# Picking one expert's result: masked products summed on two engines, or predicated copies on one

## The chip, the cores and the metric

The kernel runs on one core of one Trainium2 chip. Five engines work on it in parallel, each through its own queue in the order written: PE (TensorE, matrix multiplications and transposes), DVE (VectorE), ACT (ScalarE), POOL (GpSimd) and SP (SyncE, which only issues transfers here). They meet only at semaphores. The metric is the device time of one execution in microseconds (us).

## The reference, cut to what matters

There are two layers over x of shape (8, 512, 128), each of the form x = x + s * silu(g), where s comes from an attention and g from a mixture of experts, both of the normalised x. The change touches the second layer's mixture, in which each token takes the result of one expert of eight, and nothing is weighted:

```python
xn = _layernorm(x)
h = relu(xn @ W1 + b1)
logits = h @ W2 + b2
sel = argmax(softmax(logits))
out = 0
for e in range(8):
    mask = (sel == e)
    out = out + ((xn * mask) @ expert_W[e] + expert_b[e]) * mask
```

The first layer has nine small two-layer networks per token (eight experts, of which the two best are weighted, and a shared one).

## The kernel before, in words

The eight sequences of 512 tokens (called c, tokens in 4 tiles t of 128) pass one after another through a pipeline of three parts. Functions whose name begins with a_ are the first layer's attention and gate, those with m_ its nine networks, those with l_ the whole second layer. Round i (`iteration(i)`, i = 1 to 6) does the networks of sequence i, the second layer of sequence i-1 and the attention of sequence i+1. `head()` does what comes ahead of round 1, `tail()` the networks of sequence 7 and the second layer of sequences 6 and 7. Each engine has its own head, iteration and tail: lists of calls written out by hand. Nothing else sets the order.

Matrices are used in two parts, a high part in the fast fp32r format and the remainder (`split`, `stack`), so a product of 512 columns is three or four matmuls. All PSUM banks are in use. The two banks `UP` hold the first matmuls of the nine networks (`m_up`) and, between them in time, the results of the experts of the second layer (`l_expert`): for each tile of 128 tokens all eight experts are computed, four of them (4 x 128 = 512 columns) in one bank and four in the other, in eight calls `l_expert(c, 0)` to `l_expert(c, 7)`.

How the one result of eight is picked: `l_top8` and `l_topi` find the index of the largest logit, `l_mask` turns it into a mask of eight 0/1 values, `l_prod(c, n)` (DVE) multiplies the bank of call n by four of them into SBUF, and `l_sum(c, t)` (POOL) adds the eight products in three steps of 512, 256 and 128 columns into `sel1`. `l_gate` (ACT) takes the silu of it, `l_sg` (DVE) multiplies with the attention's result, and `l_fin` (POOL) adds to x. A bank of `UP` is free for the next call once its product is made.

Other names that are used below: `m_scale` makes act_c on DVE, `m_low` makes act_l on POOL, `l_total`, `l_recip`, `l_softmax` are the softmax of q and k (qk_sum, qk_rs, qk), `m_pT` (pT) and `m_x1` (xs) end a sequence's first layer, `l_stats`, `l_aggr`, `l_rstd`, `l_norm` (st, mv, rs, xn) normalise it for the second, `l_ctx`, `l_dinv`, `l_attm`, `l_attT` (ctxn, dinv, att, attT) end the attention. `late_parts` prepares the second layer's weights on DVE, at the end of head.

Of the kernel before, what the change touches and what calls it, by code (L numbers as in the profile page):

```python
# [45 lines left out]
def build_program(nc, x, consts, sels, w_pr, w_up, w_dn, w_pj, b_dn, vecs, rows, w_qkv, w_ex, w_p1, w_r1, w_r2, out):  # L46
    with ExitStack() as ctx:
# [28 lines left out]
        wr2 = sb("wr2", [F1 + 1, 2 * E])  # L76
# [43 lines left out]
        mask = sb("mask", [P, NT, E])  # L120
        prod = [sb(f"prod{i}", [P, 2, NT, C]) for i in range(2)]
        sum4 = [sb(f"sum4{i}", [P, NT, C]) for i in range(2)]
        sum2 = [sb(f"sum2{i}", [P, 2, C]) for i in range(2)]
# [33 lines left out]
        s_rows_zero = sem("s_rows_zero")  # L157
        s_bn0 = sem("s_bn0")
# [82 lines left out]
        s_prod = sem("s_prod")  # L241
        s_sum4 = sem("s_sum4")
        s_sum2 = sem("s_sum2")
# [21 lines left out]
        def _(sp):  # L265
# [10 lines left out]
            sp.dma_start(xs[:, 1:B].rearrange("p b t d -> p (b t) d"), x_dram(x, 1, B - 1)).then_inc(s_x_in, 16)  # L276
# [13 lines left out]
        def _(pe):  # L290
# [124 lines left out]
            def l_hid(c):  # L415
                pe.wait_ge(s_l1_ready, 1)
# [7 lines left out]
            def l_qkv(c, t):  # L424
                if t == 0:
                    pe.wait_ge(s_xl1, c + 1)
                if t == 1:
                    pe.wait_ge(s_mask, c + 1)
# [9 lines left out]
            def l_logits(c):  # L438
                pe.wait_ge(s_hT, c + 1)
                for t in range(NT):  # L440
                    last = mm(L1[:, t * 2 * E:(t + 1) * 2 * E], hT[:, t * P:(t + 1) * P], wr2[:, :])
                last.then_inc(s_lg, 1)
# [24 lines left out]
            def l_expert(c, n):  # L467
                t, half = n // 2, n % 2
                if n < 2:
                    pe.wait_ge(s_silu, after_next(c) * EX)  # L470
                    pe.wait_ge(s_l1_ready, 1)
# [4 lines left out]
                h = slice(half * 4 * C, (half + 1) * 4 * C)  # L476
                o = UP[n % 2][:, :]
                mm(o, ones_s[:, :], row_s[:, R_EXP + half * 4 * C:R_EXP + (half + 1) * 4 * C], stop=False)
# [455 lines left out]
        def _(dve):  # L934
# [227 lines left out]
            def l_top8(c):  # L1162
                dve.wait_ge(s_lg, c + 1)
                passed()
                for t in range(NT):
                    last = v.max(top8b[:, t, :], L1[:, t * 2 * E:t * 2 * E + E])
                last.then_inc(s_top8b, 1)

            def l_topi(c):
                dve.wait_ge(s_top8b, c + 1)  # L1170
                passed()
                for t in range(NT):
                    last = v.max_index(topib[:, t, :], top8b[:, t, :], L1[:, t * 2 * E:t * 2 * E + E])
                last.then_inc(s_topib, 1)

            def l_mask(c):
                dve.wait_ge(s_topib, c + 1)
                if positive(c):
                    dve.wait_ge(s_mask, c)
                v.tensor_tensor(mask[:, :, :], L1[:, 0:NT * 2 * E].rearrange("p (t u e) -> p t u e", t=NT, u=2)[:, :, 1, :],  # L1180
                                topib[:, :, 0:1].broadcast_to([P, NT, E]), ALU.is_equal).then_inc(s_mask, 1)

            def l_prod(c, n):
                t, half = n // 2, n % 2
                dve.wait_ge(s_ex, c * 2 * NT + n + 1)
                if n == 0:
                    dve.wait_ge(s_mask, c + 1)
                if half == 0:
                    if t >= 2:
                        if positive(c * NT + t - 1):  # L1190
                            dve.wait_ge(s_sum4, c * NT + t - 1)
                    else:
                        if positive(c * NT):
                            dve.wait_ge(s_sum4, c * NT)
# [41 lines left out]

            def late_parts():

                dve.wait_ge(s_late_in, 16 * 6)
                stack(row_s[0:2, :], row_r, row, cst[0:2, C_M2:C_M2 + 1])  # L1240
                v.memset(vv[:, :, C:C + 1], 1.0)
                v.memset(hT[F1:F1 + 1, :], 1.0)
                split(wqkv_h, wqkv_l, wqkv)
                split(wr1_h, wr1_l, wr1)
                split(wex_h, wex_l, wex).then_inc(s_l1_ready, 1)

            def head():
# [11 lines left out]
                a_onehot(0)  # L1259
                a_ohs(0)  # L1260
# [3 lines left out]
                a_aggr(1)  # L1264
                m_scale(0, 1)
# [25 lines left out]
            def iteration(i):  # L1291
# [17 lines left out]
                l_prod(i - 1, 0)  # L1309
# [8 lines left out]
                l_prod(i - 1, 1)  # L1318
# [4 lines left out]
                l_prod(i - 1, 2)  # L1323
                l_softmax(i - 1)
                a_onehot(i + 1)
                l_prod(i - 1, 3)
# [3 lines left out]
                l_prod(i - 1, 4)  # L1330
# [4 lines left out]
                l_prod(i - 1, 5)  # L1335
# [3 lines left out]
                l_prod(i - 1, 6)  # L1339
                l_prod(i - 1, 7)  # L1340
# [5 lines left out]
            def tail():  # L1346
# [5 lines left out]
                l_mask(B - 2)  # L1352
# [4 lines left out]
                l_max(B - 2, 1)  # L1357
                l_subtract(B - 2, 1)
                m_scale(B - 1, 6)
                l_prod(B - 2, 0)  # L1360
# [21 lines left out]
                l_prod(B - 2, 6)  # L1382
# [287 lines left out]
```

## Time and profile before

| | us |
|---|---|
| median of 3 runs (355.54 to 357.74) | 355.97 |
| the profiled execution, its own time | 353.62 |
| its span in the trace | 351.8 |
| PE busy / DVE / ACT / POOL | 309.7 / 258.4 / 192.9 / 234.4 |

The span is what the trace covers, the 1.8 us between it and the execution's own time lie around it. Busy PE time contains overlaps of matmuls in its pipeline, so 88% is less than full use of it, but small gaps don't show in it either. In the timelines a row has start, duration, engine, line, operation, output and inputs, shape, how many instructions of the kind were merged, and in brackets the engine's idle time before it and what ended that.

### The profile page before, as it was taken

What the parts mean: (1) busy time and instruction counts of PE and PEld (TensorE: products, weight loads), DVE (VectorE), ACT (ScalarE), POOL (GpSimd) and SP (SyncE); (2) the same over time, 40 slices, a digit from 0 to 9 for tenths busy, and PEclk for the clock granted to TensorE, in tenths of its full rate; (3) what the DMA queues carried; (4) which work ended last, traced back from release to release, by engine and by line L of the source; (5) the groups of instructions that cost most, each with busy time, mean ns of one, the idle gap of its engine ahead of it and who ended that gap; (6) DMA issues with size and microseconds to landing.
All of it is one profiled execution on the core that took longest, in us unless ns stands there. A gap on an engine that the chain in (4) does not pass through costs nothing.

```text
span 351.8 us, 5748 instructions
## 1 busy us (share of the span) xinstructions
PE 309.7 (88%) x1658; PEld 248.6 (71%) x1658; DVE 258.4 (73%) x810; ACT 192.9 (55%) x339; POOL 234.4 (67%) x287
## 2 busy tenths in 40 slices
PE   1889639999899989999899989999899989996972
PEld 0557428888688777888688777877788868874651
DVE  3647975688768986698768877698668875797682
ACT  3698516854478427953577427942685437821420
POOL 7239623388747986488657985498648975695194
PEclk9999967999999999999999999999999999999999
DMA  7900000000010001000000001000100001000011
GB/s 237 287 0 1 2 1 1 3 0 2 0 31 2 1 0 33 0 3 0 9 24 1 0 3 30 0 3 3 30 1 2 1 0 32 0 0 4 0 30 30
DMA packets 7284, 7.06 MB, mean 20 GB/s; under 512 B 812, under 2 KB 5828, under 8 KB 7254
## 3 DMA queue, kind: packets, MB, share of 16 engines
q1 hardware_dynamic: 7254, 6.71, 6.5%
q8 instruction: 13, 0.21, 0.3%
q14 instruction: 17, 0.14, 0.1%
HBM read 4.61 MB, written 2.10 MB: 19 GB/s over the span
## 4 chain that ended last, share of the span: by engine, by line
PE 47%; POOL 25%; DVE 10%; issue 10%; ACT 5%; POOLq 1%; DMA 0%; DVEq 0%; ACTq 0%
PE bank L293 43%; POOL sum L1491 8%; POOL sum L1496 7%; PE bank L303 4%; DVE xn L961 3%; POOL rs L1436 2%; POOL act_l L1483 2%; POOL sel L1501 2%; ACT act_s L730 1%; DVE prod L1195 1%; ACT act_h L677 1%; DVE row_s L1217 1%; POOL ohw L1462 1%; DVE act_c L1060 1%; POOL comb L1468 1%
## 5 line engine op out<-in xcount | busy, mean ns | idle before, releaser
L1483 POOL TENSOR_TENSOR act_l<-act_c,act_h 128x512 fp32r<-128x512 f32 x64 | 83.8, 1322 | 45.2 <-ACT act_h L677 44.6
L1060 DVE TENSOR_TENSOR act_c<-act_s,bank 128x512 f32<-128x512 f32 x64 | 43.9, 686 | 24.3 <-PE bank L293 8.8
L730 ACT ACTIVATE act_s<-bank,vec 128x512 f32<-128x512 f32 x72 | 48.9, 689 | 16.8 <-PE bank L293 16.5
L1491 POOL TENSOR_TENSOR sum<-prod 128x512 f32<-128x512 f32 x32 | 41.0, 1283 | 12.5 <-DVE prod L1195 12.5
L293 PE MATMUL bank<-row_s,ones_s 128*128 128x512 f32 (+1 forms) x104 | 41.5, 399 | 8.5 <-DVE attT L1160 7.1
L677 ACT ACTIVATE act_h<-act_c 128x512 fp32r<-128x512 f32 x64 | 39.2, 623 | 16.5 <-PE bank L293 14.6
L1195 DVE TENSOR_TENSOR prod<-bank,mask 128x512 f32<-128x512 f32 x64 | 42.7, 678 | 0.7 <-PE bank L293 0.7
L293 PE MATMUL bank<-xh,wup_h 128*128 128x512 f32 x72 | 32.1, 446 | 0.9 <-ACT act_s L730 0.3
L293 PE MATMUL bank<-act_h,wdn_h 128*128 128x512 f32 x72 | 29.8, 414 | 3.3 <-POOL act_l L1483 3.3
L1496 POOL TENSOR_TENSOR sum<-sum 128x256 f32<-128x256 f32 x32 | 30.8, 961 | 2.5
L677 ACT ACTIVATE xh<-bank 128x512 fp32r<-128x512 f32 x16 | 9.5, 594 | 41.5 <-PE bank L303 41.5
L293 PEld LDWEIGHTS bank<-row_s,ones_s 128*128 128x128 f32 x104 | 19.5, 188 | 16.2 <-DVE attT L1160 8.8
L293 PE MATMUL bank<-xl,wup_h 128*128 128x512 f32 x72 | 29.4, 408 | 0.0
L293 PE MATMUL bank<-xh,wup_l 128*128 128x512 f32 x72 | 29.3, 408 | 0.0
L293 PE MATMUL bank<-act_h,wdn_l 128*128 128x512 f32 x72 | 28.5, 395 | 0.0
L293 PE MATMUL bank<-act_l,wdn_h 128*128 128x512 f32 x72 | 28.4, 395 | 0.0
L293 PE MATMUL bank<-combT,sel_s 128*128 128x512 f32 x64 | 26.9, 421 | 0.1
L293 PE MATMUL bank<-wex_h,xl 128*128 128x512 f32 x64 | 25.4, 396 | 0.0
L293 PE MATMUL bank<-wex_h,xh 128*128 128x512 f32 x64 | 25.3, 396 | 0.0
L1104 DVE TENSOR_REDUCE qk_max<-bank 128x32 f32<-128x256 f32 x32 | 13.4, 418 | 16.1 <-ACT vv L677 16.1
L293 PE MATMUL bank<-wex_l,xh 128*128 128x512 f32 x64 | 25.2, 393 | 0.0
L1501 POOL TENSOR_TENSOR sel<-sum 128x128 f32<-128x128 f32 x32 | 18.9, 592 | 2.5
(164 smaller groups left out, 759.9 us busy)
## 6 DMA issues: line engine op xcount, KB each, us to landing
out<-xs SPq DMA_DIRECT2D x8, 256.0 KB, 2.3
wup<-w_up SPq DMA_DIRECT2D x1, 576.0 KB, 3.8
wdn<-w_dn SPq DMA_DIRECT2D x1, 576.0 KB
wex<-w_ex SPq DMA_DIRECT2D x1, 512.0 KB
cst<-consts SPq DMA_DIRECT2D x1, 281.5 KB, 2.9
xs<-x SPq DMA_DIRECT2D x1, 256.0 KB, 2.8
wqkv<-w_qkv SPq DMA_DIRECT2D x1, 192.0 KB
wpj<-w_pj SPq DMA_DIRECT2D x1, 64.0 KB, 2.6
```

Source lines behind the costliest of these rows:

```text
L293: return nc.tensor.matmul(o, l, r, start=start, stop=stop, skip_group_check=True)
L303: last = nc.tensor.transpose(o(t), src(t), ident[0:n, 0:n])
L677: return nc.scalar.activation(o, i, ACT.Identity, **kw)
L730: nc.scalar.activation(act_s[k][:, :], UP[k % 2][:, :], ACT.Silu, bias=vec[:, V_UP + e:V_UP + e + 1]).then_inc(s_silu, 1)
L961: last = v.scalar_tensor_tensor(xn[:, t, :], src(t), mv[:, t, 0:1], rs_ps[:, t:t + 1].broadcast_to([P, C]), ALU.subtract, ALU.mult)
L1060: v.tensor_tensor(act_c[k % NC][:, :], act_s[k][:, :], CB[:, :], ALU.mult).then_inc(s_scaled, 1)
L1104: v.tensor_reduce(qk_max[:, t, :], z, AX_X, ALU.max).then_inc(s_qk_max, 1)
L1195: v.tensor_tensor(prod[t % 2][:, half], UP[n % 2][:, :].rearrange("p (e d) -> p e d", d=C), mask[:, t, half * 4:half * 4 + 4].rearrange("p ...
L1483: g.tensor_tensor(act_l[k % NR][:, :], src[:, :], act_h[k % NR][:, :].bitcast(F32), ALU.subtract).then_inc(s_act_l, 1)
L1491: g.tensor_tensor(sum4[b][:, :, :], prod[b][:, 0], prod[b][:, 1], ALU.add).then_inc(s_sum4, 1)
L1496: g.tensor_tensor(sum2[b][:, :, :], sum4[b][:, 0:2, :], sum4[b][:, 2:4, :], ALU.add).then_inc(s_sum2, 1)
L1501: g.tensor_tensor(sel1[:, t, :], sum2[b][:, 0, :], sum2[b][:, 1, :], ALU.add).then_inc(s_sel1, 1)
```

## The change

The mask and the three sums on POOL go. The index of the best expert is cut into its three bits (`bits`, by a bitwise and with 4, 2, 1), and `l_pick(c, t)` on DVE narrows 8 results to 1 in four instructions, of which each waits for the one before: where bit 4 is set, copy the upper four experts over the lower four (512 columns, inside PSUM); where bit 2 is set, the upper two of these over the lower two (256 columns, inside PSUM); copy the first to `sel1` (128 columns); where bit 1 is set, copy the second over it. The upper bank is free after the first of them, the lower one after the last. The two halves of a tile are computed in swapped order. An extra column block that carried the numbers 0 to 7 through the logits goes with the mask.

In the head, the second layer's weights are loaded ahead of the seven other sequences instead of behind them, the memsets of row_s, vv and hT are on POOL later than before, and `late_parts` is cut in three: the experts' weights (`wex_parts`) ahead of `a_ohs(0)`, the bias rows (`row_parts`) ahead of `m_scale(0, 1)`, and the rest where it was.

```diff
-            for dst, src in ((row, rows), (wqkv, w_qkv), (wex, w_ex), (wp1, w_p1), (wr1, w_r1), (wr2, w_r2)):
...
+            sp.dma_start(xs[:, 1:B].rearrange("p b t d -> p (b t) d"), x_dram(x, 1, B - 1)).then_inc(s_x_in, 16)
...
             def l_expert(c, n):
-                t, half = n // 2, n % 2
+                t, upper = n // 2, 1 - n % 2
...
-                    pe.wait_ge(s_prod, c * 2 * NT + n - 1)
+                    if upper:
+                        pe.wait_ge(s_four, c * NT + t)
+                    else:
+                        pe.wait_ge(s_sel1, c * NT + t)
...
-            def l_prod(c, n):
...
-                v.tensor_tensor(prod[t % 2][:, half], UP[n % 2][:, :].rearrange("p (e d) -> p e d", d=C),
-                                mask[:, t, half * 4:half * 4 + 4].rearrange("p (e o) -> p e o", o=1).broadcast_to([P, 4, C]),
-                                ALU.mult).then_inc(s_prod, 1)
+            def l_pick(c, t):
+
+                def bit(b, n):
+                    return bits[c % 2][:, t, b:b + 1].broadcast_to([P, n])
+
+                dve.wait_ge(s_ex, c * 2 * NT + 2 * t + 2)
...
+                v.copy_predicated(UP[0][:, :], bit(0, 4 * C), UP[1][:, :]).then_inc(s_four, 1)
+                dve.wait_ge(s_four, c * NT + t + 1)
+                v.copy_predicated(UP[0][:, 0:2 * C], bit(1, 2 * C), UP[0][:, 2 * C:4 * C]).then_inc(s_two, 1)
+                dve.wait_ge(s_two, c * NT + t + 1)
+                v.tensor_copy(sel1[:, t, :], UP[0][:, 0:C]).then_inc(s_one, 1)
+                dve.wait_ge(s_one, c * NT + t + 1)
+                v.copy_predicated(sel1[:, t, :], bit(2, C), UP[0][:, C:2 * C]).then_inc(s_sel1, 1)
...
+            def row_parts():
+                dve.wait_ge(s_late_in, 16 * 6)
+                dve.wait_ge(s_late_zero, 2)
+                stack(row_s[0:2, :], row_r, row, cst[0:2, C_M2:C_M2 + 1])
+
+            def wex_parts():
+                dve.wait_ge(s_late_in, 16 * 6)
+                split(wex_h, wex_l, wex).then_inc(s_l1_ready, 1)
...
-                l_prod(i - 1, 6)
-                l_prod(i - 1, 7)
+                l_pick(i - 1, 3)
...
-            def l_sum(c, t):
...
-                g.tensor_tensor(sum4[b][:, :, :], prod[b][:, 0], prod[b][:, 1], ALU.add).then_inc(s_sum4, 1)
...
-                g.tensor_tensor(sum2[b][:, :, :], sum4[b][:, 0:2, :], sum4[b][:, 2:4, :], ALU.add).then_inc(s_sum2, 1)
...
-                g.tensor_tensor(sel1[:, t, :], sum2[b][:, 0, :], sum2[b][:, 1, :], ALU.add).then_inc(s_sel1, 1)
...
+            def late_constants():
+                g.memset(row_s[:, :].bitcast(F32), 0.0)
```

PE's list of calls is as before. On DVE the products move. At the end of a round, the rows before stand so on DVE (an x4 is four instructions, one for each tile; "bank" is any PSUM bank):

```order
L945 BN_STATS st<-xs 128x6 x4
L1195 TENSOR_TENSOR prod<-bank,mask 128x512
L1141 RECIPROCAL dinv<-bank 128x32 x2
L1150 TENSOR_TENSOR att<-bank,dinv 128x128 x4
L950 BN_AGGR mv<-st 128x2 x4
L1195 TENSOR_TENSOR prod<-bank,mask 128x512 x2
L1160 TENSOR_TENSOR attT<-bank,qT 128x512
```

The same place on DVE in the changed kernel:

```order
L948 BN_STATS st<-xs 128x6 x4
L1199 COPY_PREDICATED bank<-bits,bank 128x512
L1201 COPY_PREDICATED bank<-bits,bank 128x256
L1203 COPY sel<-bank 128x128
L1205 COPY_PREDICATED sel<-bits,bank 128x128
L1144 RECIPROCAL dinv<-bank 128x32 x2
L1153 TENSOR_TENSOR att<-bank,dinv 128x128 x4
L953 BN_AGGR mv<-st 128x2 x4
L1199 COPY_PREDICATED bank<-bits,bank 128x512
L1201 COPY_PREDICATED bank<-bits,bank 128x256
L1203 COPY sel<-bank 128x128
L1205 COPY_PREDICATED sel<-bits,bank 128x128
```

Three products ahead of attT have become eight instructions, and the first four of them stand ahead of dinv. In the middle of a round, DVE's rows up to pT before:

```order
L1120 RECIPROCAL qk_rs<-qk_sum 128x128
L1021 MAX_INDEX topi<-top,kvg 128x8 x4
L1195 TENSOR_TENSOR prod<-bank,mask 128x512
L1125 TENSOR_TENSOR qk<-qk,qk_rs 128x1024
L1028 TENSOR_TENSOR onehot<-cst,topi 128x64
L1195 TENSOR_TENSOR prod<-bank,mask 128x512
L1067 TENSOR_TENSOR pT<-g0T,sTb 128x512
```

The same place on DVE in the changed kernel:

```order
L1123 RECIPROCAL qk_rs<-qk_sum 128x128
L1024 MAX_INDEX topi<-top,kvg 128x8 x4
L1128 TENSOR_TENSOR qk<-qk,qk_rs 128x1024
L1031 TENSOR_TENSOR onehot<-cst,topi 128x64
L1199 COPY_PREDICATED bank<-bits,bank 128x512
L1201 COPY_PREDICATED bank<-bits,bank 128x256
L1203 COPY sel<-bank 128x128
L1205 COPY_PREDICATED sel<-bits,bank 128x128
L1070 TENSOR_TENSOR pT<-g0T,sTb 128x512
```

The two products have gathered into one pick between onehot and pT; another pick stands some rows earlier, ahead of qk_sum, where a single product stood. At the end of the head, DVE's rows between the last act_c and pT before, of which the changed kernel keeps the four with wqkv and wr:

```order
L1214 CAST row_r<-row 2x1920
L1217 SCALAR_TENSOR_TENSOR row_s<-row_r,cst,row 2x1920
L1241 MEMSET vv 128x4
L1242 MEMSET hT 1x512
L1207 CAST wqkv_h<-wqkv 128x384
L1210 TENSOR_TENSOR wqkv_l<-wqkv,wqkv_h 128x384
L1207 CAST wr_h<-wr 128x64
L1210 TENSOR_TENSOR wr_l<-wr,wr_h 128x64
L1207 CAST wex_h<-wex 128x1024
L1210 TENSOR_TENSOR wex_l<-wex,wex_h 128x1024
```

The rows with wex now stand ahead of the first oh_s, those with row_r and row_s ahead of the first act_c.

## Rows read from the trace of the kernel before

**Rows 1.** The page: busy us (share) xinstructions of each engine.
```profile
PE 309.7 (88%) x1658; PEld 248.6 (71%) x1658; DVE 258.4 (73%) x810; ACT 192.9 (55%) x339; POOL 234.4 (67%) x287
```

**Rows 2.** The page: the chain that ended last, by engine.
```profile
PE 47%; POOL 25%; DVE 10%; issue 10%; ACT 5%; POOLq 1%; DMA 0%; DVEq 0%; ACTq 0%
```

**Rows 3.** Busy time by engine in one round, with instruction counts and TensorE's clock.
```profile
209.90:248.75 38.85, 37.34 (x209) 30.64 (x208) 30.45 (x99) 22.72 (x41) 28.21 (x35) 1.00 0.03 8
```

**Rows 4.** Timeline of PE at the round's end and start.
```profile
245.04 0.60 PE L303 MATMUL bank<-cst,att 128*128 128x128 f32 x4
246.69 0.50 PE L293 MATMUL bank<-row_s,ones_s 128*128 128x512 f32 x1 [1.06 <-DVE attT L1160]
...
248.38 0.65 PE L303 MATMUL bank<-cst,xn 128*128 128x128 f32 x4 [0.29 <-DVE xn L961]
```

**Rows 5.** Timeline of DVE at the round's end.
```profile
242.11 0.69 DVE L1195 TENSOR_TENSOR prod<-bank,mask 128x512 f32<-128x512 f32 x1
243.09 0.57 DVE L1141 RECIPROCAL dinv<-bank 128x32 f32<-128x32 f32 x2 [0.29 <-PE bank L293]
243.70 0.89 DVE L1150 TENSOR_TENSOR att<-bank,dinv 128x128 f32<-128x128 f32 x4
...
244.78 1.26 DVE L1195 TENSOR_TENSOR prod<-bank,mask 128x512 f32<-128x512 f32 x2
245.95 0.69 DVE L1160 TENSOR_TENSOR attT<-bank,qT 128x512 f32<-128x512 f32 x1
247.00 0.17 DVE L956 COPY bank<-rs 128x4 f32<-128x4 f32 x1 [0.36 <-POOL rs L1436]
247.20 1.12 DVE L961 SCALAR_TENSOR_TENSOR xn<-xs,mv,bank 128x128 f32<-128x128 f32 x4
```

**Rows 6.** DVE, all instructions of a form: count, busy us, mean ns.
```profile
L1195 DVE TENSOR_TENSOR prod<-bank,mask 128x512 f32<-128x512 f32 x64 | 42.7, 678 | 0.7 <-PE bank L293 0.7
...
L1109 DVE TENSOR_TENSOR qk<-bank,qk_max 128x256 f32<-128x256 f32 x32 | 13.3, 414 | 0.1
...
L1132 DVE TENSOR_TENSOR ctxn<-bank,cst 128x128 f32<-128x128 f32 x8 | 2.2, 281 | 0.4 <-PE bank L293 0.4
```

**Rows 7.** POOL, the widest of the sums: count, busy us, mean ns.
```profile
L1491 POOL TENSOR_TENSOR sum<-prod 128x512 f32<-128x512 f32 x32 | 41.0, 1283 | 12.5 <-DVE prod L1195 12.5
```

**Rows 8.** Timeline of DVE in the middle of the round.
```profile
230.98 0.68 DVE L1195 TENSOR_TENSOR prod<-bank,mask 128x512 f32<-128x512 f32 x1
...
237.12 0.68 DVE L1067 TENSOR_TENSOR pT<-g0T,sTb 128x512 f32<-128x512 f32 x1
238.67 0.73 DVE L1051 SCALAR_TENSOR_TENSOR oh_s<-oh_r,cst,bank 24x512 fp32r<-24x512 f32 x1 [0.87 <-ACT oh_r L677]
```

**Rows 9.** Timeline of PE in the middle of the round.
```profile
238.99 0.60 PE L303 MATMUL bank<-cst,pT 128*128 128x128 f32 x4
```

**Rows 10.** Timeline of DVE in the head.
```profile
20.64 0.73 DVE L1051 SCALAR_TENSOR_TENSOR oh_s<-oh_r,cst,bank 24x512 fp32r<-24x512 f32 x1 [1.89 <-ACT oh_r L677]
...
25.64 0.69 DVE L1060 TENSOR_TENSOR act_c<-act_s,bank 128x512 f32<-128x512 f32 x1 [2.31 <-PE bank L293]
...
37.17 1.39 DVE L1214 CAST row_r<-row 2x1920 fp32r<-2x1920 f32 x1
38.60 2.21 DVE L1217 SCALAR_TENSOR_TENSOR row_s<-row_r,cst,row 2x1920 fp32r<-2x1920 f32 x1
...
43.03 0.69 DVE L1207 CAST wex_h<-wex 128x1024 fp32r<-128x1024 f32 x1
...
44.90 0.68 DVE L1067 TENSOR_TENSOR pT<-g0T,sTb 128x512 f32<-128x512 f32 x1
```

**Rows 11.** Timeline of POOL in the head.
```profile
38.78 3.16 POOL L1483 TENSOR_TENSOR act_l<-act_c,act_h 128x512 fp32r<-128x512 f32 x1 [1.22 <-ACT act_h L677]
```

**Rows 12.** The page: busy tenths of the DMA engines in 40 slices of 8.8 us.
```profile
DMA  7900000000010001000000001000100001000011
```

**Rows 13.** Timeline of PE in the tail.
```profile
339.14 0.66 PE L303 MATMUL bank<-cst,qk 128*128 128x128 f32 x4 [0.92 <-DVE qk L1125]
```

More of the change, by code:

```diff
@@ L119, in build_program @@
         top8b, topib = sb("top8b", [P, NT, E]), sb("topib", [P, NT, E], U32)
[L120 to L123, printed above, removed]
+        bits = [sb(f"bits{i}", [P, NT, 3], U32) for i in range(2)]
+        bit_of = sb("bit_of", [P, 3], U32)
         sel1 = sb("sel1", [P, NT, C])
@@ L440, in l_logits @@
                 for t in range(NT):
-                    last = mm(L1[:, t * 2 * E:(t + 1) * 2 * E], hT[:, t * P:(t + 1) * P], wr2[:, :])
+                    last = mm(L1[:, t * E:(t + 1) * E], hT[:, t * P:(t + 1) * P], wr2[:, :])
                 last.then_inc(s_lg, 1)
@@ L1165, in l_top8 @@
                 for t in range(NT):
-                    last = v.max(top8b[:, t, :], L1[:, t * 2 * E:t * 2 * E + E])
+                    last = v.max(top8b[:, t, :], L1[:, t * E:(t + 1) * E])
                 last.then_inc(s_top8b, 1)
@@ L1177, in l_mask @@
                 dve.wait_ge(s_topib, c + 1)
[L1178 to L1181, printed above, removed]
-            def l_prod(c, n):
-                t, half = n // 2, n % 2
-                dve.wait_ge(s_ex, c * 2 * NT + n + 1)
-                if n == 0:
-                    dve.wait_ge(s_mask, c + 1)
[L1188 to L1194, printed above, removed]
-                v.tensor_tensor(prod[t % 2][:, half], UP[n % 2][:, :].rearrange("p (e d) -> p e d", d=C),
-                                mask[:, t, half * 4:half * 4 + 4].rearrange("p (e o) -> p e o", o=1).broadcast_to([P, 4, C]),
-                                ALU.mult).then_inc(s_prod, 1)
+                if c == 0:
+                    dve.wait_ge(s_bit_of, 3)
@@ L1235, in wdn_parts @@
                 split(wdn_h, wdn_l, wdn).then_inc(s_wdn_ready, 1)
+            def row_parts():
[5 more added lines that the diff above has]
+                split(wex_h, wex_l, wex).then_inc(s_l1_ready, 1)
             def late_parts():
[L1239 to L1242, printed above, removed]
                 split(wqkv_h, wqkv_l, wqkv)
-                split(wr1_h, wr1_l, wr1)
-                split(wex_h, wex_l, wex).then_inc(s_l1_ready, 1)
+                split(wr1_h, wr1_l, wr1).then_inc(s_l1_ready, 1)
             def head():
@@ L1259, in head @@
                 a_onehot(0)
+                wex_parts()
                 a_ohs(0)
@@ L1509, in half_power @@
             def half_power():
+                for b in range(3):
+                    g.memset(bit_of[:, b:b + 1], E >> (b + 1)).then_inc(s_bit_of, 1)
                 g.memset(mhalf[:, :], -0.5).then_inc(s_memset_ready, 1)
@@ L1512, in half_power @@
                     g.memset(rows_of[:, :], 0.0)
-                for rows_of in (sel_s, bdn_s, wsum_s, oh_s, combT):
+                for rows_of in (sel_s, bdn_s, wsum_s, oh_s):
                     g.memset(rows_of[:, :].bitcast(F32), 0.0)
-                g.memset(row_s[:, :].bitcast(F32), 0.0).then_inc(s_rows_zero, 1)
+                g.memset(combT[:, :].bitcast(F32), 0.0).then_inc(s_rows_zero, 1)
                 pool.wait_ge(s_memset_ready, 1)
+            def late_constants():
+                g.memset(row_s[:, :].bitcast(F32), 0.0)
+                g.memset(vv[:, :, C:C + 1], 1.0).then_inc(s_late_zero, 1)
+                pool.wait_ge(s_late_zero, 1)
+                g.memset(hT[F1:F1 + 1, :], 1.0).then_inc(s_late_zero, 1)
+                pool.wait_ge(s_late_zero, 2)
             def wup_low():
@@ L1609, in constants @@
     return c
-def numbers():
-    s = np.zeros((F1 + 1, E), np.float32)
-    s[F1] = np.arange(E)
-    return s
 def selectors():
@@ L1660 @@
         "w_p1": a["L1_attn_Wp"].T, "w_r1": a["L1_ffn_W1"],
-        "w_r2": np.concatenate([np.concatenate([a["L1_ffn_W2"], a["L1_ffn_b2"][None]]), numbers()], axis=1),
+        "w_r2": np.concatenate([a["L1_ffn_W2"], a["L1_ffn_b2"][None]]),
     }
```

101 lines of the change are left out of this document (38 added, 63 removed).

## The prediction

> **What bounds the kernel now.** I read the busy shares first: PE 88%, DVE 73%, POOL 67% [rows 1]. The chain that ended last gives POOL a quarter of the span [rows 2], which invites the thought that work taken off POOL shortens it. So I went to one round, 38.85 us, with PE busy for 37.34 [rows 3], and looked for the places where PE really waits. There are two that matter, both at the round's end [rows 4]: after its transposes of att at 245.04 it waits 1.06 us for DVE's attT, and ahead of the transposes of xn 0.29 us. A third, short one comes just behind, for ACT. Everywhere else PE runs at its own pace, so a round can lose about 1.5 us at most by taking waits away, whatever engine is relieved, and it gets longer as soon as something makes PE wait elsewhere or longer here. The question is what DVE does just ahead of these two places [rows 5]: att, a pair of products, attT, then a wait of 0.36 for POOL's rs, and xn. DVE is nearly full from about 231 us to xn; its idle times there are this 0.36, 0.29 ahead of dinv [rows 5] and 0.87 ahead of oh_s [rows 8]. Those 1.5 us are all the slack it has for more work.
>
> **Price of a pick.** No copy_predicated is in the trace. A DVE instruction with one input in PSUM takes 0.68 us for 512 columns, 0.41 for 256, 0.28 for 128 [rows 6]. That is the nearest row for each of the four, so I take 0.68 + 0.41 + 0.28 + 0.28 = 1.65. What chaining adds is to be seen in rows 5: independent instructions start before the one ahead has ended (two products from 244.78, attT at 245.95, so 0.59 each for 0.68 of duration), while att, which needs dinv, starts 0.04 after its end (243.09 + 0.57 = 243.66, then 243.70). Three such steps are 0.12, and the last one lets its successor in 0.09 early: 1.65 + 0.12 - 0.09, about 1.7 us for a pick. The two products that it replaces take 1.17. So each pick costs DVE 0.5 us more, 2 us per round, against 1.5 us of slack that isn't all in the right place.
>
> Bounds: if a predicated copy streamed as the fastest DVE copy in the trace, wex_h with 1024 columns in 0.69 [rows 10], the three would be 0.42, 0.28 and 0.21 and a pick 1.2. Upwards, an instruction with one more operand costs 0.73 for 512 columns [rows 8], a pick of 1.8; one that took two passes over its 896 columns (about 1.1 ns each by the difference of the 512 and 256 rows) 2.6. Slowest of all is dinv with 0.57 for 64 columns, nine times as much per column [rows 5]; a copy does no division, and I leave that end out. I take 1.7, since three of the four operands' shapes and places have a row of their own.
>
> The Trainium skill (VectorE: DVE Perf Modes, The DRAIN you can't avoid) states that eight copies with a semaphore after each take as long as eight with one at the end, so that chaining costs nothing. By that rule a pick would take 1.3 us. The trace disagrees: +0.04 and -0.09 in rows 5 are 0.13 apart.
>
> **A round, step by step.** PE's order is unchanged. In the middle, DVE's work ahead of pT was three products (from 230.98 [rows 8]: one, later two) and is now two picks: 3.4 - 1.8 = +1.6. pT was at 237.12 and ended 237.80, well ahead of PE's transposes of it at 238.99 [rows 9]; it would end at 239.4, so PE stands at 239.5, 0.5 us late, and all behind it moves by that. DVE gets its 1.6 down to the same 0.5, with 0.87 from the idle time ahead of oh_s and 0.6 from the product that no longer stands behind it. Then pick 2 stands where one product stood, at 242.11 + 0.5. It ends its 1.7 us at 244.3, and dinv, which was at 243.09 after an idle 0.29, starts then: +1.2. att and mv follow as before, so pick 3 starts at 244.78 + 1.2 = 246.0 and attT at 247.7 instead of 245.95: +1.75. The wait of 0.36 for rs goes, because POOL no longer has sums ahead of it, and because DVE is later. xn starts at 248.4 + 0.2 = 248.6 instead of 247.20, about +1.35, and the next round's first matmuls wait for the transposes of xn. PE's wait for attT grows from 1.06 to about 1.9. Sum: **+1.35 us per round, 8.1 us for six rounds.** POOL's own 41.0 us of widest sums [rows 7] with the two narrower forms behind them were running beside PE, and taking them away gives only the 0.36 counted above. Swapping the halves costs nothing: both banks are free or filled in turn, and the upper one is freed by the pick's first instruction. The smaller mask and the narrower logits are some 0.1 us of hidden time.
>
> **The tail.** Sequence 6's second layer runs beside the last networks, as in a round but with DVE even fuller; by the same replay xn of sequence 7 is 1.9 us later. Sequence 7's second layer has nothing beside it. There PE and DVE wait for each other: the upper matmuls of tile t+1 wait for the first instruction of pick t, the lower ones for its last. Picks 0 and 1 stand ahead of qk_sum, recip and softmax and push them by about 1.7 us; pick 2 stands behind softmax, and PE has the upper matmuls of tile 3 ahead of its transposes of qk, so these, at 339.14 before [rows 13], also wait for pick 2's first instruction and a bank's matmuls (0.7 + 0.9). Pick 3 stands ahead of dinv with 1.7 instead of 0.7. POOL's last sums had been done ahead of need. With a few tenths that overlap this makes +3.4. **Tail: +5.3 us.**
>
> **The head.** Behind the last act_c, row_r and row_s (37.17 to 40.81) and wex (43.03 to 44.90) go from DVE: 5.5 us, and two memsets, about 6 in all, ahead of pT [rows 10]. But PE's own last networks were not done then either: act_l on POOL took 3.16 us at 38.78 [rows 11] where an operation of that width takes 1.28 [rows 7], while row_s ran. With that gone, the last network ends some 1.2 to 1.9 us earlier, and this becomes what pT waits for. The new places: wex's 1.9 us fit into the idle 1.89 ahead of oh_s; row_r and row_s need 3.6 us where DVE idles 2.31 [rows 10], so the first act_c is at least 1.2 us later, and every network behind hangs on it. In this very time POOL does the small steps to comb and the rs for xn of sequence 1. If row_s holds them up as it held up act_l, act_c and xn are about 1.7 us later, at worst 3. The start may gain a few tenths from the memset of row_s moving behind the first rs, which I don't count. Loading the weights ahead of the seven sequences has room: the transfers finish by about 18 us in either order [rows 12], and DVE needs sequence 1 after the oh_s of 20.64. Net **-1.5 us**, between -6 (all of it hidden) and +1.
>
> The Trainium skill (SBUF — State Buffer, Who interferes with whom) says that a DVE instruction with two SBUF inputs and a GpSimd one that reads SBUF block each other for a whole instruction. Rows 11 agree with it: 3.16 against 1.28. By it the worse end, +1, would be the head's; the sum would be 2.5 us higher.
>
> **Sum.** 8.1 + 5.3 - 1.5 = +11.9 on the profiled execution's 353.6, or 365.5. That execution is 2.4 below the median of the runs, 355.97, to which I add the same: **367.9 us**, 3.3% slower.
>
> **Rivals.**
> A, faster: DVE's slack takes the picks and POOL's share of the chain really goes. For it: POOL's 25% [rows 2]. Against: rows 4, where DVE and not POOL is waited for. It decides from a pick of 1.3 us or less. Price: 0.4 to 1 us off each round, 4 us in all, the head -4, the tail 0: 348. Chance 0.10.
> B, no change: chained instructions overlap as independent ones do, and a pick is 1.65 - 4 x 0.09 = 1.3 us. Against it stands the start of att in rows 5, for it only that the chained forms here are others. Then a round is 1.35 - 4 x 0.36, about 0; the tail, where seven picks count, 5.3 - 2.5 = 2.8; the head -1.5: 357.3. Chance 0.12.
> C, much slower: the predicated copy takes more than one pass, a pick is near 2.3 or more. Each round +2.4 more, the tail +4, 387. Chance 0.10. For it only that nothing like it is in the trace.
> The forecast itself has 0.68, and with it the head's best end, -6, which gives 363.
>
> **How the numbers follow.** A measurement of this kernel tells a change of about 1% (3.6 us) from none. Faster is A's 0.10; same is B's 0.12 and 0.02 of the forecast's low end; the rest, 0.76, slower. The forecast's own range is 360 (a pick of 1.55 and the head at -4) to 375 (1.8 and the head at +1, a few more tenths in the tail). For 8 in 10 I leave out A and the upper half of C: 355 to 381.
>
> **What would show it.** In the changed profile: the four rows of a pick with 0.68, 0.41, 0.28, 0.28 us and gaps of 0.04; DVE's busy time up by 10 us to about 268; POOL's down by its three kinds of sums, of which the widest alone are 41.0; a round of 40.2 us instead of 38.85; PE waiting about 0.5 us ahead of the transposes of pT and 1.9 for attT; POOL's rs done before DVE asks for it; act_l at the head's end at 1.3 us; the last sg about 5 us later than by the head's shift alone. The prediction is wrong if a pick's chain is shorter than 1.4 us, if a cover I didn't see lets DVE do picks earlier than 230.98, or if the head alone gives back 6 us.

## The result, and the profile after

Beside each other on one chip, the changed kernel took 377.29 us (median of 4 runs, 376.86 to 377.54), the kernel before 356.73 (median of 4, 355.54 to 357.74). The ratio is 1.061, interval 1.0556 to 1.0664: **6.1% slower**, 20.6 us. The forecast was slower by 11.9, to 367.9. The measured time lies above the range that the forecast gave for itself, 360 to 375, and inside the wider one of 355 to 381. The profiled executions span 375.4 and 351.8 us, 23.6 apart, since the profiled one of before was among its shortest.

The page of the changed kernel, busy us by engine, then TensorE's granted clock in 40 slices of 9.4 us (9 is 90% or more), then the shares of the chain that ended last. They answer to rows 1 and 2.

```profile
PE 324.6 (86%) x1658; PEld 258.3 (69%) x1658; DVE 270.9 (72%) x872; ACT 192.6 (51%) x339; POOL 147.6 (39%) x196
...
PEclk9999969999999989998999999998999999985986
...
PE 50%; DVE 25%; issue 14%; POOL 4%; ACT 3%; DMA 1%; SPq 1%; POOLq 0%; DVEq 0%; ACTq 0%
```

POOL lost 86.8 us of work and its share of the chain fell from 25% to 4%, but DVE's rose from 10% to 25%: the chain was rerouted and got longer. DVE has 12.5 us more work. PE has the same 1658 matmuls and 14.9 us more busy time; that can only be matmuls that ran slower, and the clock line shows where: beside the 6 at the head's end there are 8s at three of the rounds' ends, and 8, 5, 8 and 6 among the last five slices, in the tail.

The pick itself was sized rightly. DVE by form (count, busy us, mean ns), which answers to rows 6:

```profile
L1199 DVE COPY_PREDICATED bank<-bits,bank 128x512 f32<-128x512 uint32 x32 | 22.0, 688 | 1.4 <-PE bank L293 1.3
L1201 DVE COPY_PREDICATED bank<-bits,bank 128x256 f32<-128x256 uint32 x32 | 13.7, 429 | 1.1
L1205 DVE COPY_PREDICATED sel<-bits,bank 128x128 f32<-128x128 uint32 x32 | 9.7, 302 | 1.1
L1203 DVE COPY sel<-bank 128x128 f32<-128x128 f32 x32 | 9.3, 291 | 1.1
```

Now DVE's timeline at a round's end, which answers to rows 5:

```profile
252.52 0.88 DVE L1153 TENSOR_TENSOR att<-bank,dinv 128x128 f32<-128x128 f32 x4
253.32 0.37 DVE L953 BATCH_NORM_AGGREGATE mv<-st 128x2 f32<-128x6 f32 x4
253.61 0.67 DVE L1199 COPY_PREDICATED bank<-bits,bank 128x512 f32<-128x512 uint32 x1
254.32 0.43 DVE L1201 COPY_PREDICATED bank<-bits,bank 128x256 f32<-128x256 uint32 x1
254.78 0.29 DVE L1203 COPY sel<-bank 128x128 f32<-128x128 f32 x1
255.11 0.30 DVE L1205 COPY_PREDICATED sel<-bits,bank 128x128 f32<-128x128 uint32 x1
255.31 0.68 DVE L1163 TENSOR_TENSOR attT<-bank,qT 128x512 f32<-128x512 f32 x1
255.91 0.16 DVE L959 COPY bank<-rs 128x4 f32<-128x4 f32 x1
256.10 1.12 DVE L964 SCALAR_TENSOR_TENSOR xn<-xs,mv,bank 128x128 f32<-128x128 f32 x4
```

A pick runs from 253.61 to the start of attT at 255.31: 1.70 us. Each link starts 0.03 to 0.04 after the end of the one ahead. There is no idle time in this stretch, and the wait for POOL's rs is gone.

The surprise is on PE, just behind attT. First the round's end at 174 us, then the same place one round later, which answer to rows 4:

```profile
174.31 0.79 PE L293 MATMUL bank<-row_s,ones_s 128*128 128x512 f32 x1 [1.93 <-DVE attT L1163]
174.90 1.91 PE L293 MATMUL bank<-wp,attT 128*128 128x128 f32 x8
176.60 1.05 PE L303 MATMUL bank<-cst,xn 128*128 128x128 f32 x4
...
215.92 0.50 PE L293 MATMUL bank<-row_s,ones_s 128*128 128x512 f32 x1 [1.93 <-DVE attT L1163]
...
217.15 0.66 PE L303 MATMUL bank<-cst,xn 128*128 128x128 f32 x4
```

Both times PE waits 1.93 us for attT, as forecast (1.9). But at 174 the matmul behind the wait takes 0.79 us instead of 0.50, and the transposes of xn 1.05 instead of 0.66; from the wait's end to those transposes it is 2.29 us against 1.23. The windows say why (length, busy time of PE, PEld, DVE, ACT and POOL, granted clock, DMA): stretches behind a wait, then whole rounds from xn to xn and the two stretches of the tail. They answer to rows 3.

```profile
91.50:96.00 4.50, 4.46 (x19) 4.04 (x20) 2.16 (x7) 1.45 (x3) 0.00 (x0) 0.62 0.00 0
...
256.00:262.00 6.00, 5.86 (x24) 4.93 (x25) 2.73 (x8) 2.56 (x5) 0.56 (x1) 0.72 0.00 0
```

```profile
174.00:180.00 6.00, 5.53 (x22) 4.70 (x23) 2.74 (x9) 2.31 (x5) 0.32 (x1) 0.72 0.00 0
214.00:220.00 6.00, 3.91 (x22) 3.15 (x23) 4.24 (x12) 2.16 (x5) 1.18 (x2) 1.00 0.00 0
```

```profile
174.36:215.97 41.61, 39.09 (x208) 31.76 (x208) 32.00 (x107) 22.68 (x41) 16.99 (x22) 0.96 0.03 8
215.97:256.10 40.13, 37.61 (x208) 30.32 (x208) 31.90 (x107) 22.66 (x41) 17.00 (x22) 1.00 0.03 8
256.10:297.72 41.62, 39.19 (x208) 31.85 (x208) 31.88 (x107) 22.66 (x41) 16.98 (x22) 0.96 0.02 7
297.72:334.36 36.64, 32.96 (x163) 26.11 (x163) 26.73 (x74) 18.55 (x33) 13.97 (x12) 1.00 0.03 8
334.36:375.40 41.04, 27.03 (x105) 21.76 (x105) 19.58 (x56) 8.15 (x15) 2.54 (x2) 0.71 0.04 13
```

Of two rounds with the same instructions, the one at a granted clock of 1.00 takes 40.13 us and its neighbours, at 0.96, 41.61 and 41.62. TensorE has two levels, 2.4 GHz (1.00) and 1.2 GHz (0.5), so 0.62 to 0.72 in these windows means that a good part of each was spent at the lower one. The wait of 1.93 us stands just ahead of it; in the kernel before, where it is 1.06 [rows 4], the rounds have 1.00 [rows 3]. In the tail, mean clock 0.71, PE has its longest waits behind the head:

```profile
335.54 1.12 PE L303 MATMUL bank<-cst,xn 128*128 128x128 f32 x4 [3.15 <-DVE xn L964]
...
358.68 0.79 PE L293 MATMUL bank<-row_s,ones_s 128*128 128x512 f32 x1 [2.77 <-DVE bank L1199]
...
360.55 1.05 PE L303 MATMUL bank<-cst,qk 128*128 128x128 f32 x4
```

The last of these answers to rows 13. But a long wait doesn't always bring the clock down. In the tail of the kernel before stand a wait of 2.37 us and, behind it, a stretch at full clock:

```profile
321.62 0.66 PE L303 MATMUL bank<-cst,xn 128*128 128x128 f32 x4 [2.37 <-DVE xn L961]
...
324.00:340.00 16.00, 13.26 (x63) 9.70 (x64) 11.43 (x32) 4.58 (x11) 6.56 (x7) 1.00 0.00 0
```

So the theory after the result was: the forecast's waits came as forecast, and on top of them the waits lower TensorE's clock, at four of the six rounds' ends and in the tail. Rivals: that the fallen clock only goes along with something else in the picks that costs the time, and that the new head does harm.

### The profile page after: what moved, and what is told of

The parts are those of the page before. It is cut to its first block, busy times and chain, and to the rows that moved or that the text cites. A ratio compares the mean times of both kernels' runs of the same rounds, so it can differ in the third digit from the quotient of the medians.

```text
span 375.4 us, 5645 instructions
## 1 busy us (share of the span) xinstructions
PE 324.6 (86%) x1658; PEld 258.3 (69%) x1658; DVE 270.9 (72%) x872; ACT 192.6 (51%) x339; POOL 147.6 (39%) x196
## 4 chain that ended last, share of the span: by engine, by line
PE 50%; DVE 25%; issue 14%; POOL 4%; ACT 3%; DMA 1%; SPq 1%; POOLq 0%; DVEq 0%; ACTq 0%
PE bank L293 45%; PE bank L303 5%; DVE bank L1199 4%; DVE bank L1201 3%; DVE qk L1128 2%; POOL rs L1438 2%; DVE qk_sum L1119 2%; DVE sel L1203 2%; DVE st L948 1%; DVE qk_rs L1123 1%; DVE pT L1070 1%; DMA sel<-sels 1%; DVE att L1153 1%; DVE attT L1163 1%; DVE topi L1024 1%
## 5 line engine op out<-in xcount | busy, mean ns | idle before, releaser
L1485 POOL TENSOR_TENSOR act_l<-act_c,act_h 128x512 fp32r<-128x512 f32 x64 | 82.0, 1294 | 43.5 <-ACT act_h L680 43.1
L293 PE MATMUL bank<-row_s,ones_s 128*128 128x512 f32 (+1 forms) x104 | 44.8, 431 | 17.2 <-DVE attT L1163 12.4
L293 PEld LDWEIGHTS bank<-row_s,ones_s 128*128 128x128 f32 x104 | 20.6, 198 | 28.5 <-DVE attT L1163 14.0
L1490 POOL TENSOR_TENSOR xs<-xs,sg 128x512 f32<-128x512 f32 x8 | 10.3, 1288 | 71.5 <-DVE sg L1212 71.5
L293 PE MATMUL bank<-xh,wup_h 128*128 128x512 f32 x72 | 33.0, 458 | 0.6 <-ACT act_s L733 0.5
L1434 POOL TENSOR_SCALAR ve<-mv 128x4 f32<-128x4 f32 x16 | 5.0, 315 | 53.4 <-DVE mv L953 52.0
L1199 DVE COPY_PREDICATED bank<-bits,bank 128x512 f32<-128x512 uint32 x32 | 22.0, 688 | 1.4 <-PE bank L293 1.3
L293 PEld LDWEIGHTS bank<-xh,wup_h 128*128 128x128 f32 x72 | 14.8, 206 | 5.7 <-ACT act_s L733 3.3
```

The costliest lines, as they stand in the source:

```text
L293: return nc.tensor.matmul(o, l, r, start=start, stop=stop, skip_group_check=True)
L1199: v.copy_predicated(UP[0][:, :], bit(0, 4 * C), UP[1][:, :]).then_inc(s_four, 1)
L1485: g.tensor_tensor(act_l[k % NR][:, :], src[:, :], act_h[k % NR][:, :].bitcast(F32), ALU.subtract).then_inc(s_act_l, 1)
L1490: g.tensor_tensor(x_c, x_c, sg[:, :, :], ALU.add).then_inc(s_fin, 1)
```

## The experiments

Experiments 1, 2, 3 and 5 stood beside 17 runs of the kernel before (median 354.47), the others beside 29 (354.23).

**1. Only the picks.** The changed kernel with the head's order of before.

```
 def head():                      # DVE
     a_onehot(0)
-    wex_parts()
     a_ohs(0)
...
     a_aggr(1)
-    row_parts()
     m_scale(0, 1)
...
 def late_parts():
+    stack(row_s[0:2, :], row_r, row, cst[0:2, C_M2:C_M2 + 1])
...
+    split(wex_h, wex_l, wex).then_inc(s_l1_ready, 1)
```

> The picks of the changed kernel with the head of the kernel before (weights loaded last and prepared in one piece ahead of pT, memsets of row_s, vv and hT as before). Theory 1 (the picks cost nearly all, in DVE's chain and in TensorE's clock behind it; the new head gives only what the traces differ by at xn of sequence 0, 50.02 against 50.27 us): 377 to 378 us, as the changed kernel. Rival (the new head costs time later, as it delays the first act_c by 1.6 us): clearly below the changed kernel, 373 or less.

Measured: 377.63 us, ratio 1.0645 (1.0582 to 1.0707). That is the changed kernel's 1.061 again, so the picks carry the whole loss. Its profiled execution (379.19) spans 377.4 with a granted clock of 0.932. There the clock fell at five of the six rounds' ends.

**2. Only the new head.** The converse: products and sums as before, and the changed kernel's order of loads, memsets and `late_parts`.

```
-            def late_parts():
+            def row_parts():
                 dve.wait_ge(s_late_in, 16 * 6)
+                dve.wait_ge(s_late_zero, 2)
                 stack(row_s[0:2, :], row_r, row, cst[0:2, C_M2:C_M2 + 1])
...
+            def wex_parts():
+                dve.wait_ge(s_late_in, 16 * 6)
                 split(wex_h, wex_l, wex).then_inc(s_l1_ready, 1)
```

> The new head (weights first, wex and the bias rows prepared early, memsets moved) with the masked products and sums of the kernel before. Theory 1: within 0.5 us of the kernel before, 356 to 357. My prediction's head term says -1.5, 355. Rival (the head costs): 358 or more.

Measured: 355.31, ratio 1.002 (0.9983 to 1.0057), so neither gain nor harm, and that rival fell. The interval, -0.6 to +2.0 us, also leaves out the -1.5 of the forecast's head. In its profile the first xn of sequence 0 starts 0.7 us earlier than before, at 49.56 instead of 50.27. Why not more is read in the changed kernel's own head. DVE first, then POOL, beside each other in time:

```profile
23.92 1.15 DVE L1222 CAST row_r<-row 2x1920 fp32r<-2x1920 f32 x1 [0.22 <-issue]
25.10 2.20 DVE L1225 SCALAR_TENSOR_TENSOR row_s<-row_r,cst,row 2x1920 fp32r<-2x1920 f32 x1
27.23 0.67 DVE L1063 TENSOR_TENSOR act_c<-act_s,bank 128x512 f32<-128x512 f32 x1
```

```profile
23.93 1.25 POOL L1478 TENSOR_TENSOR comb<-comb 128x32 fp32r<-128x32 f32 x1
25.26 2.10 POOL L1434 TENSOR_SCALAR ve<-mv 128x4 f32<-128x4 f32 x1
```

POOL's comb ends with row_r and its ve with row_s, within 0.11 us. In the whole profile comb has a mean of 0.38 us over eight, this one included, which leaves 0.25 for the other seven; ve has 0.315 over sixteen, which leaves 0.20. So 0.25 became 1.25 and 0.2 became 2.10 while a DVE instruction on only two partitions ran. The first act_c came at 27.23 instead of 25.64 [rows 10]. The Trainium skill (SBUF — State Buffer, Who interferes with whom) states that a DVE instruction with two SBUF inputs and a POOL one that reads SBUF exclude each other for a whole instruction, and names casts among those that can do it in a faster mode. The rows agree, with row_s for the first and the cast row_r for the second.

**3. Work for PE during the wait.** In the changed kernel, seven matmuls whose result nobody reads stand between `l_attT` and `l_proj`, where PE waits for attT. DVE and all waits are as they were.

```
+            def filler(n):
+                for _ in range(n):
+                    mm(CB[:, :], ones_s[:, :], row_s[:, 0:512])
...
                 l_attT(i - 1)
+                filler(7)
                 l_proj(i - 1)
```

> The changed kernel with seven matmuls of 512 columns more per round, on PE between the transposes of att and the projection that waits 1.9 us for attT. They write the bank CB, which nobody reads before it is written again, so the result stays. Seven of them take 1.6 us at full clock, inside the wait. Theory 1 (the wait of 1.9 us lets the clock go to 1.2 GHz for 3.4 us, which costs some 1.3 us per round in five of six rounds): the granted clock is 1.0 in all rounds, each round is 40.1 us, the whole is 6 to 8 us faster than the changed kernel, 370 to 371. Rival (the clock follows something else, or the half clock hides behind DVE): no change, or 1 us slower.

Measured: 371.34, ratio 1.048 (1.043 to 1.0529), so 42 added matmuls took 6 us off (6.3 against experiment 1, on the same chip). PE at a round's end, and the round behind it:

```profile
211.05 1.86 PE L293 MATMUL bank<-row_s,ones_s 128*128 128x512 f32 x7
213.22 0.50 PE L293 MATMUL bank<-row_s,ones_s 128*128 128x512 f32 x1 [0.31 <-DVE attT L1169]
214.46 0.66 PE L303 MATMUL bank<-cst,xn 128*128 128x128 f32 x4
```

```profile
213.28:253.40 40.12, 39.22 (x215) 31.52 (x215) 31.90 (x107) 22.65 (x41) 16.95 (x22) 1.00 0.03 8
```

The fillers fill the wait (0.31 is left), attT comes when it came, and every round but the first now has a clock of 1.00 and takes 40.12 to 40.15 us. That is to 0.02 us the length of the changed kernel's one round at full clock. Had the picks cost the time in another way, the rounds would have stayed at 41.6, so this rival fell too. Of the 6.5 us between the profiled executions, the six rounds give 5.6. The rest is not the fillers' work: the head is 1.4 longer, and the stretch from xn of sequence 7 to the end, which has no fillers here, takes 38.72 us at a clock of 0.79 instead of 41.04 at 0.71. In it a wait of 2.77 us, as long as in the changed kernel, is followed by a clock of 1.00.

**4. Fillers in the tail too.** Experiment 3, and fillers at three places of the tail, which cover its waits of 3.15 and 2.77 us. The next one, of 2.32 for att, stays.

```
                 l_attT(B - 2)
+                filler(12)
                 l_xT(B - 1)
                 l_proj(B - 2)
+                filler(3)
                 l_hid(B - 1)
...
                 l_expert(B - 1, 5)
+                filler(11)
                 l_expert(B - 1, 6)
```

> The changed kernel with the seven extra matmuls per round, and 26 more of 512 columns in PE's waits of the tail: 12 behind the transposes of att of sequence 6 (wait of 3.15 us for xn), 3 ahead of the hidden layer of sequence 7, 11 ahead of the upper matmuls of the last tile (wait of 2.8 us for a pick). All write the bank CB and change no result. Theory (most of what the tail lost beyond my 5.3 us, from xn of sequence 7 to the end 41.0 us against 31.4, is TensorE at 1.2 GHz): the clock is full in the tail, and the whole is 4 to 6 us below the 371.3 of the kernel with the rounds' matmuls alone, 365.5 to 367. Rival (the tail is DVE's chain of picks alone): no change, 371.

Measured: 366.85, ratio 1.0393 (1.0356 to 1.0431). What is left against the kernel before is 366.85 - 354.23 = 12.6 us. The two stretches of its tail:

```profile
292.44:329.10 36.66, 34.96 (x173) 27.98 (x174) 26.72 (x75) 18.56 (x33) 13.97 (x12) 1.00 0.03 8
329.10:364.30 35.20, 24.08 (x123) 17.93 (x121) 19.47 (x56) 8.04 (x15) 2.55 (x2) 0.92 0.05 15
```

The last one takes 35.20 instead of 41.04 us, at a clock of 0.92 instead of 0.71. That is still not 1.00, but the low clock lies behind 359 us, where PE has only 0.53 us of work left; up to there it is 1.00. So the clock of this stretch has at most 0.3 us in the 12.6.

**5. A pick of two instructions.** The changed kernel with the second and the fourth instruction of a pick left out; the result of a tile is then that of a wrong expert for many tokens, but everything around it stays.

```
-                v.copy_predicated(UP[0][:, 0:2 * C], bit(1, 2 * C), UP[0][:, 2 * C:4 * C]).then_inc(s_two, 1)
-                dve.wait_ge(s_two, c * NT + t + 1)
-                v.tensor_copy(sel1[:, t, :], UP[0][:, 0:C]).then_inc(s_one, 1)
-                dve.wait_ge(s_one, c * NT + t + 1)
-                v.copy_predicated(sel1[:, t, :], bit(2, C), UP[0][:, C:2 * C]).then_inc(s_sel1, 1)
+                v.tensor_copy(sel1[:, t, :], UP[0][:, 0:C]).then_inc(s_sel1, 1)
```

> The changed kernel with the picks cut to two instructions: the predicated copy of 512 columns and the copy of 128 columns out of the lower bank. The second and the fourth instruction (predicated, 256 and 128 columns) are left out, so only one bit of the expert's number is used and the output is that of expert 0 or 4. A pick is 1.0 us instead of 1.72, and everything else, PE's order and waits too, is as in the changed kernel. Theory 1 (DVE's chain of picks and the clock behind it): a round falls by 1.35 + 1.3 plus what POOL's freed queue gives, to 38.3 to 38.9 us, the whole to 353 to 357. Rival (the cost lies in PE waiting for both halves of a tile, or in the new order): it stays above 365.

Measured: 356.12, ratio 1.0057 (1.0023 to 1.0091). DVE at a round's end, and one round:

```profile
243.38 0.70 DVE L1199 COPY_PREDICATED bank<-bits,bank 128x512 f32<-128x512 uint32 x1 [0.36 <-PE bank L293]
244.11 0.29 DVE L1201 COPY sel<-bank 128x128 f32<-128x128 f32 x1
244.32 0.68 DVE L1163 TENSOR_TENSOR attT<-bank,qT 128x512 f32<-128x512 f32 x1
```

```profile
206.52:245.10 38.58, 37.14 (x208) 30.53 (x208) 29.35 (x99) 22.65 (x41) 16.96 (x22) 1.00 0.03 8
```

A pick is now 0.94 us, shorter than the pair of products (1.17), and the round 38.58 us against 38.85 [rows 3]. 0.27 is all that a round gains even so, with POOL's sums gone altogether; what taking away the sums alone would bring, no run shows. PE's wait for attT is 1.27 or 1.28 us here, 0.2 longer than before, and rounds 2 to 6 all have the full clock. Two chained instructions fewer per pick (4 x 0.76 = 3.0 us of DVE per round) are worth about 20 us in the whole kernel. It is still not faster than before: in the profiled executions its six rounds are 2.8 us shorter, but its tail is 4.0 longer.

**6. Only wex early.** Of the new head, only the order of loads and the experts' weights ahead of `a_ohs(0)`; row_r and row_s, which held up POOL, stay late.

```
                 a_onehot(0)
+                wex_parts()
                 a_ohs(0)
```

> The kernel before with one part of the new head alone: the second layer's weights are loaded ahead of the seven sequences, and wex is prepared ahead of the first oh_s, while the bias rows stay ahead of pT. Theory (row_r and row_s in their new place hold up comb and the first act_c, and that ate the head's gain): 1 to 2 us below the kernel with the whole new head, 0.5 to 1.9 below the kernel before. Rival (PE's last networks set the end of the head, whatever is taken from DVE): within 0.5 us of the kernel before.

Measured: 355.10, ratio 1.0015 (0.9991 to 1.0039): nothing gained. DVE, POOL and PE at the head's end:

```profile
45.01 0.69 DVE L1067 TENSOR_TENSOR pT<-g0T,sTb 128x512 f32<-128x512 f32 x1 [0.66 <-ACT g0T L747]
```

```profile
39.99 3.18 POOL L1487 TENSOR_TENSOR act_l<-act_c,act_h 128x512 fp32r<-128x512 f32 x1 [1.20 <-ACT act_h L677]
```

```profile
43.32 0.47 PE L293 MATMUL bank<-act_h,wdn_h 128*128 128x512 f32 x1 [3.29 <-POOL act_l L1487]
```

pT starts at 45.01, before at 44.90 [rows 10]. DVE now gets to it early and waits 0.66 us for g0T, which comes from PE's last network, which waits for act_l, which row_s still holds at 3.18 us. Counted from the start of that act_l, pT comes 1.1 us sooner (5.02 instead of 6.12). But act_l itself starts 1.2 later in this execution (39.99 instead of 38.78), and of that 0.8 is there already at the first oh_s (21.44 instead of 20.64). And xn of sequence 0 starts at 51.90 instead of 50.27, because TensorE's clock falls sooner: its small matmuls ahead of the transposes of pT take 0.63 us a pair instead of 0.38. So about 1.1 of the 1.9 us of wex were on the path, and this execution lost them again elsewhere; whether every one does, a single profile can't say. In the median nothing is left of the 0.5 to 1.9 us that were expected.

**7. Fillers in the head of before.** The kernel before has its own stretch at half clock, from about 47 to 57 us. Three groups of fillers stand in PE's gaps there.

```
                 a_out(1)
+                filler(3)
                 m_pT(0)
+                filler(11)
                 a_sT(1)
+                filler(5)
                 l_xT(0)
```

> The kernel before with 19 extra matmuls of 512 columns in PE's idle stretches at the head's end (3 ahead of the transposes of pT, 11 behind them, 5 behind sT of sequence 1), which write the bank CB and change no result. Theory (half clock for 10 us from 47 us on costs round 1 what it takes longer than the others, 41.5 against 38.9 us): round 1 takes 39 to 40 us, the whole is 1.5 to 2 us faster than before. Rival (the clock falls for what comes ahead of 45 us): no change.

Measured: 353.25, ratio 0.9974 (0.9947 to 1.0001). Round 1 falls from 41.49 to 38.84 us, but sequence 0's xn starts at 52.59 instead of 50.27: the stretch at half clock only moved ahead, where PE's own work and the fillers (of 512 columns each) then ran slowly. The 1.0 us of gain is within the noise, and less than expected:

```profile
43.00:48.00 5.00, 5.00 (x20) 3.15 (x19) 3.45 (x14) 1.27 (x2) 0.00 (x0) 0.54 0.00 0
```

**8. The two together.** Experiments 6 and 7 in one kernel.

> The kernel before with both: wex prepared early and the 19 extra matmuls at the head's end. If both hold, their gains add: 2 to 4 us below the kernel before. If the rivals hold, no change.

Measured: 352.37, ratio 0.996 (0.9937 to 0.9983), 1.9 us faster than before and the fastest of all; a gain that stands clear of its interval, but a small one. Neither part shows it alone (+0.9 and -1.0 us, both within the noise), and no run shows how they work together.

## Why the prediction was right in direction and short in size

**What bounds the kernel.** Held: with POOL's sums gone and a pick even shorter than two products, a round gained 0.27 us (experiment 5), and DVE ahead of attT and xn set the round.

**The pick.** Held: 0.69, 0.43, 0.29 and 0.30 us and links of 0.03 to 0.04, in all 1.70 for a forecast 1.7. The rule by which chaining costs nothing (the Trainium skill, VectorE: DVE Perf Modes, The DRAIN you can't avoid) would have made it 1.3; here the trace disagrees.

**A round.** A round at full clock was 40.13 for a forecast 40.2; PE waited 1.93 for attT (1.9), DVE no longer for rs. Ahead of pT the wait was smaller, 0.24 instead of 0.5:

```profile
165.26 0.66 PE L303 MATMUL bank<-cst,pT 128*128 128x128 f32 x4 [0.24 <-DVE pT L1070]
```

**The step that failed is the one from a wait to a time.** The round's sum counted the wait for attT at its own length, 1.06 to 1.9, and the tail's sum did the same. No term was there for what a longer wait does to TensorE's clock, and the price of every matmul behind it was taken as unchanged. Experiments 3 and 4 measure that term. In the profiled executions:

| us | measured | of it clock | without | forecast |
|---|---|---|---|---|
| head, to xn of sequence 0 | -0.25 | | -0.25 | -1.5 |
| rounds 1 to 6 | +11.9 | 5.5 | 6.4 | 8.1 |
| tail, to xn of sequence 7 | +2.25 | 0 | 2.25 | 1.9 |
| tail, the rest | +9.7 | 5.8 | 3.8 | 3.4 |
| sum | +23.6 | 11.3 | 12.3 | 11.9 |

The rounds' clock is what rounds 2, 3, 4 and 6 (41.34, 41.43, 41.61, 41.62) have over 40.13; the tail's is 41.04 less the 35.20 of experiment 4. The column without clock is close to the forecast, and so is experiment 4's 12.6. A warning stood in the profile of before: its rounds are all 38.8 to 38.9 but for the first, 41.5, with the only 6 and 7 of its clock line behind PE's waits at the head's end. The rounds' 6.4 are five times 1.28. Round 1 was even with before (41.57 against 41.49), as both carry a stretch of half clock from the head. From 42 to 60 us the mean clock is 0.81 in the changed kernel and 0.72 before, which makes about 7 us of it against 10; the shorter stretch hid what the round lost otherwise. In the median it is 20.6 and not 23.6 because executions of the kernel before differ (353.3 to 357.7, granted clock 0.966 to 0.984), and the profiled one was short. The added 2.4 us raised the forecast's time for a reason of their own while the missing term held it down, so 367.9 is nearer to 377.3 than the sum alone, 365.5, would be: that is luck. So is it that 377.3 lies within 355 to 381. The upper end was kept open for rival C, a predicated copy of more than one pass, which is not what happened.

The tail's 5.8 us of clock are those of the profiled execution. In experiment 3, without fillers there, the same stretch lost 3.5 (38.72 less 35.20).

**The head.** Mis-sized: -0.25 for -1.5. Row_r and row_s delayed the first act_c by 1.6 us, where the forecast had at least 1.2, and 1.7 with POOL held up. Over POOL's ve and rs they delayed xn of sequence 1 by more, 28.78 instead of 26.43 us, and the later networks with it. And pT became the waiter, for 3.52 us:

```profile
28.58 0.17 DVE L959 COPY bank<-rs 128x4 f32<-128x4 f32 x1 [0.68 <-POOL rs L1438]
28.78 1.12 DVE L964 SCALAR_TENSOR_TENSOR xn<-xs,mv,bank 128x128 f32<-128x128 f32 x4
...
44.62 0.69 DVE L1070 TENSOR_TENSOR pT<-g0T,sTb 128x512 f32<-128x512 f32 x1 [3.52 <-ACT g0T L750]
```

So act_l at the end did take 1.26 us instead of 3.16, but it started at 41.13 instead of 38.78 [rows 11], these same 2.35 us later, and the gain was spent before it was made.

**The rivals.** A asked for a pick of 1.3 or less, B for overlapping links: both fell with the pick's 1.70, and experiment 5 shows that even with a pick of 0.94 there is no gain in the whole (356.12 against 354.47), since the tail loses more (4.0) than the rounds gain (2.8). A's price had the tail at 0. C fell with 0.69 for 512 columns; its terms, 14.4 and 4 on 367.9, add up to 386.3 and not 387, and rows 6 give 1.03 ns a column and not 1.1.

**Still open:** why the same wait of 1.93 us lowered the clock at 174 and not at 216 or 298, and why longer ones, 2.37 in the tail of before and 2.77 in experiment 3, did not. The rounds have the same instructions, and in experiment 1 only one place is spared, at 258. So that filling the wait keeps the clock is shown, in five rounds of each of two experiments; when a wait that is left lowers it is not. Executions of the changed kernel differ too, with a mean granted clock of 0.941 in three and 0.956 in one. The Trainium skill (TensorE: Matmul & The Clock Gate, Part 1) states that activity releases the throttle, and that the point of transition varies from run to run. The rows agree with the first: behind the fall at 91.5 us PE is busy, and from 96 to 131 the clock is 1.00. For the second they show only something near it, that the falls come at other places in another execution.

## What to carry to other kernels

Where PE is nearly full and waits for DVE at one point per round, price added DVE work there twice: the wait itself (here 1.28 us a round), and a clock that may fall behind it (1.2 to 1.5 us more behind four of six such waits, 3.5 to 5.8 in the tail). If the wait can't be avoided, matmuls that nobody reads are a cheap cover: 42 of them gave back 6 us. And an engine's share of the chain says who was last, not what its removal is worth: POOL had 25% of it, and a round without POOL's sums and with less work on DVE as well was 0.27 us shorter.

## What the runs showed of the hardware

- A predicated copy of f32 out of PSUM, into PSUM or (128 columns) into SBUF, costs about what a plain operation of its width does: 0.69, 0.43 and 0.30 us for 512, 256 and 128 columns.
- A link of dependent DVE instructions starts 0.03 to 0.04 us after the end of the one ahead, where an independent one starts up to 0.1 before it (att's 252.52 + 0.88 = 253.40, mv at 253.32).
- A wait of 1.93 us on TensorE stood ahead of a stretch at 1.2 GHz (0.62 to 0.72 over 4.5 to 6 us) at four of six round ends, and ahead of none at the other two; a wait of 1.06 never did in the rounds of before, nor one of 1.27 in those of experiment 5. Yet 2.37 us in the tail of before and 2.77 in that of experiment 3 stood ahead of a clock of 1.00.
- Matmuls that nobody reads, put into the wait, kept the clock at 1.00 in all rounds but the first, 40.12 to 40.15 us each instead of up to 41.62.
- A DVE instruction on two partitions held POOL's small operations for its full length: 0.25 became 1.25, 0.2 became 2.10 us.
